# A causal mask carried by staircase rows in both passes over the scores, with the rows spread by transfers

## The chip, the cores and the metric

One core of one Trainium2 chip runs the whole program. The metric is the device time of one execution in microseconds (us), here the median of three runs. A profile of one further execution shows what each engine did: PE is TensorE, PEld its weight loads, DVE VectorE, ACT ScalarE, POOL GpSimd, SP SyncE, which issues most DMA transfers here. The core has 16 DMA engines.

## What is computed

A sandwich block over `x` of 16 batches, 512 tokens, 128 channels, 16 heads of 8 dimensions: normalise, causal attention with rotary embedding, normalise and add, then a mixture of 16 experts (two per token) beside a shared expert, normalise and add. The change touches the attention alone:

```python
q = apply_rope(q, cos, sin)
k = apply_rope(k, cos, sin)
att = jnp.einsum('bhqd,bhkd->bhqk', q, k) * (1.0 / math.sqrt(HS))
causal = jnp.tril(jnp.ones((Tx, Tx), bool))
att = jnp.where(causal[None, None, :, :], att, jnp.float32(-10000000000.0))
att = jax.nn.softmax(att, axis=-1)
y = jnp.einsum('bhqk,bhkd->bhqd', att, v)
```

## The kernel before

**Scores in two passes.** q and k of a head are split into three bf16 parts each, and the nine products of parts are laid out as 72 contraction rows (9 x 8 dimensions; `ROWS`). The first pass (steps `p`, lines 1554 to 1568) has queries on the output's partitions, and VectorE takes the maximum of each row (`mx`, line 1324). The maxima, negated and in three parts, become rows 72 to 74 of q (`ROWS` to `SROWS`), against rows of ones in k. The second pass (steps `s`, lines 1514 to 1528) has keys on the partitions and goes through 75 rows, so that a score leaves it with its query's maximum already subtracted; ScalarE takes the exponential into `prob` (tiles `values`, line 978); steps `v` (lines 1529 to 1538) multiply it with the values. The second pass and `v` leave out key blocks above the diagonal: key block `kb` of 128 keys meets the queries from `kb * 128` on, 512, 384, 256 or 128 columns.

**The mask.** Inside the 128 x 128 block on the diagonal the first pass masks by staircase rows: 43 more rows (75 to 117, up to `MROWS`) whose products add a large negative number wherever the key is later than the query, so the diagonal block is a matmul of its own through 118 rows (line 1566) and the rest one through 72 (line 1564). In the second pass GpSimd zeroes the later keys behind the exponential: a step `mask` for each group of four heads and each key block (line 890), which a `v` step waits for (line 1530).

**The staircase.** GpSimd builds it once in `stairs` (lines 803 to 815). It has to stand in q and k of both buffers (`qk4[:, 0..3]`, even and odd batches), for 16 heads x 4 blocks of 128 columns. Four steps `stairs` do that at the start, two on ScalarE (line 1045) and two on VectorE (line 1232), each writing 64 rows (from 64 on, `HALF_ROWS`) of one side of one buffer. SyncE waits for them (lines 682 to 684) before it lets the shuffles write rows 0 to 74 of that buffer.

**The order.** Each engine runs through the same list of steps and does those that are its own. `START` is the list before the first full iteration, `ORDER` one iteration, `DRAIN` the end. A step works on the batch of the iteration plus its offset: `s0.3` is unit 3 of group 0 of the current batch, `p12` a unit of the first pass of the next one, `@` gives another offset. The start of a batch is a chain: input tile (`xt`, line 657), statistics on VectorE, normalising on GpSimd, transposes and projections on TensorE, rotation on VectorE (`cos`) and GpSimd (`sin`, `R`), transposes (`T`), three parts on ScalarE, VectorE and GpSimd (`spread`), a store of the parts to DRAM (`parts_scratch`, line 707) and their shuffle back to q and k as 72 rows (lines 632 and 636, seven transfers for each half of the heads, the last of them a zero row, line 639). The first `p` waits for the shuffles of the low half.

**The shuffle's shapes.** A shuffle writes 24 rows, and its source has 8 as its outermost count:

```python
sp.dma_start(q4[e][rows, hs_, :],
             bass.AP(q_a.tensor, q_a.offset + at, [[NH * T, HS], [0, NPART], [1, NH // 2 * T]])
             ).then_inc(shuffled[e][half], 16)
```

Other transfers that the prediction names: `blank` fills spare rows in DRAM (line 615, 128 rows), `xt` and `parts_scratch` have 128 rows on both sides, the zero row 3 rows of 8 pieces of 1 KB, the expert weights `w2` (line 662, tile `front`) 88 rows and `w13` (line 669, tile `qk`) 112.

Of the kernel before, what the change touches and what calls it, by code (L numbers as in the profile page):

```python
# [23 lines left out]
MROWS = SROWS + -(-P // STAIR)  # L24
HALF_ROWS = 64
AHEAD, APART = 2.0 ** 34, 2.0 ** 46
# [37 lines left out]
def wait(eng, sem, value):  # L64
# [12 lines left out]
P2_N = len(P2_UNITS)  # L77
FOLDED = 3 * NPART
# [26 lines left out]
)  # L105
START = (
# [76 lines left out]
def program(nc, x, Wq, bq, Wk, bk, Wv, bv, Wp, bp, gate_w, gate_b, w1, b1, w3, b3, w2, b2,  # L183
# [17 lines left out]
    with ctx:  # L201
# [93 lines left out]
        k_stairs = sem("k_stairs")  # L295
        q_stairs = sem("q_stairs")
# [33 lines left out]
        masked = sem("masked")  # L330
# [18 lines left out]
        N_STAIR = 6  # L349
        N_W = 10 * 16  # L350
# [56 lines left out]
        def apart(eng):  # L407

            eng.sem_inc(waits_passed, 1)
# [186 lines left out]
        def _(sp):  # L596
# [43 lines left out]

            def body(i):
# [11 lines left out]
                if i > -4 and exists(i, 4):  # L653

                    wait(sp, xn_ready, i + 4)
                    apart(sp)
                    sp.dma_start(xt[:], x_v[i + 4]).then_inc(x_in, 16)
                if exists(i, 0):
                    maxima_in(i, e, 1)
# [17 lines left out]
                if exists(i, 2):  # L677

                    wait(sp, p2_scores, i * P2_N * NG + P2_N * NG // 2)
                    apart(sp)  # L680
                    if i < 0:
                        sp.wait_ge(k_stairs, i + 3)
                        sp.wait_ge(q_stairs, i + 3)
                        wait(sp, rows_filled, 16 * (i + 2))
                        sp.dma_start(k4[e][ROWS:SROWS, :, :], free_ap(onesb[0:NPART, :], [[0, NH * NT], [1, P]])).then_inc(rows_filled, 16)
                    sp.wait_ge(parts_out, 16 * (i + 3))
                    shuffle(i + 2, e, 0)
# [91 lines left out]
        def _(pool):  # L779
# [51 lines left out]
            def body(i):  # L831
                for step in steps_at(i, B):
# [53 lines left out]
                    elif step.what == "mask":  # L886

                        pool.wait_ge(exp_done, b * P2_N * NG + P2_N * step.group + (4, 8, 10, 11)[n])
                        apart(pool)
                        nc.gpsimd.affine_select(  # L890
                            out=prob[n][:, :, 0:P], in_=prob[n][:, :, 0:P], compare_op=ALU.is_ge, fill=0.0,
                            base=0, pattern=[[0, HG], [1, P]], channel_multiplier=-1).then_inc(masked, 1)
# [67 lines left out]
        def _(act):  # L960

            act.wait_ge(ident_ready, N_IDENT + N_STAIR)
            def body(i):
                for step in steps_at(i, B):
# [70 lines left out]
                    elif step.what == "X":  # L1035
                        act.wait_ge(x_transposed, b + 1)
                        wait(act, v_made, b - 2)
                        wait(act, qk_made, b - 2)
                        nc.scalar.activation(xnT[b % 3][:], unit[:, 0, :], ACT.Copy).then_inc(xnT_ready, 1)
                    elif step.what == "T":  # L1040
                        act.wait_ge(qk_transposed, b + 1)
                        wait(act, parts_out, 16 * b)
                        nc.scalar.activation(parts[:, :, 0, :], unit[:], ACT.Copy).then_inc(part1_ready, 1)
                    elif step.what == "stairs" and n % 2 == 1:
                        nc.scalar.activation(free_ap(qk4[HALF_ROWS:P, n - 1, 0, :], [[P, NH * NT], [1, P]]),
                                             free_ap(stairs[HALF_ROWS:P, 0, :], [[0, NH * NT], [1, P]]), ACT.Copy).then_inc(q_stairs, 1)
                    elif step.what == "second":
                        act.wait_ge(rest_ready, b + 1)
                        nc.scalar.activation(parts[:, :, 1, :], rest[:], ACT.Copy).then_inc(part2_ready, 1)
# [40 lines left out]
        def _(dve):  # L1090
# [128 lines left out]
            def body(i):  # L1219
                for step in steps_at(i, B):  # L1220
# [8 lines left out]
                    elif step.what == "stairs" and n % 2 == 0:  # L1229
                        if n == 0:  # L1230
                            dve.wait_ge(ident_ready, N_IDENT + N_STAIR)
                        nc.vector.tensor_copy(free_ap(qk4[HALF_ROWS:P, n + 1, 0, :], [[P, NH * NT], [1, P]]),
                                              free_ap(stairs[HALF_ROWS:P, 1, :], [[0, NH * NT], [1, P]])).then_inc(k_stairs, 1)
# [203 lines left out]
        def _(pe):  # L1437
# [10 lines left out]
            def body(i):  # L1448
                for step in steps_at(i, B):
# [64 lines left out]
                    elif step.what == "s":  # L1514
# [3 lines left out]
                        if n == 0 and g == 0 and b < 2:  # L1518
                            pe.wait_ge(rows_filled, 16 * (b + 1))
# [3 lines left out]
                        for k, h4 in enumerate(hs_):  # L1523
                            h = g * HG + h4
                            last = nc.tensor.matmul(score[SCORE_RING.buffer(b, step)][:, k * N:(k + 1) * N],  # L1525
                                                    k4[e][0:SROWS, h, kb * P:(kb + 1) * P], q4[e][0:SROWS, h, kb * P:T],
                                                    start=True, stop=True)
                        last.then_inc(p2_scores, 1)
                    elif step.what == "v":
                        pe.wait_ge(masked, (b * NG + g) * NT + n + 1)  # L1530
# [23 lines left out]
                    elif step.what == "p":  # L1554
                        if n % (P1_N // 2) == 0:
                            pe.wait_ge(shuffled[e][n // (P1_N // 2)], through(b, e, N_SHUFFLE))
# [193 lines left out]
```

## Time and profile before

| | |
|---|---|
| median of three runs | 1124.18 us (1123.86 to 1126.87) |
| the profiled execution's own time | 1123.36 us |
| its span, first to last instruction | 1121.4 us |
| TensorE busy | 1050.1 us, 94% |
| VectorE, ScalarE, GpSimd busy | 836.0, 745.7, 827.9 us |
| GpSimd's masking (line 890), 256 instructions | 162.2 us |
| second-pass matmuls (line 1525), 1024 | 230.2 us |

A busy time is the union of an engine's instructions. Matmuls are pipelined and each is drawn with its whole way through the array, so that busy shares of TensorE are an upper view; the distance from one start to the next is what a matmul costs in a stream. A DMA share of 1.00 means all 16 engines moving packets.

### The profile page before, as it was taken

To read this page: it belongs to the slowest core of one execution; us is meant where nothing else is said; L and a number is where in the kernel's file an instruction comes from. 1 tells how busy PE (TensorE), PEld (TensorE's weight loads), DVE (VectorE), ACT (ScalarE), POOL (GpSimd) and SP (SyncE) were. 2 spreads that over 40 slices of the span, in tenths; PEclk is the share of its full clock that TensorE was granted. 3 is DMA by queue.
4 is the path that set the end of the run, shared out by engine and by line. 5 is a ranking of instruction groups with operands and counts; after the bars stand their busy time and mean duration, and the time that the engine had idled before them with its cause. 6 is when DMAs were issued, how large, how long until landed. Compare 5 with 4: busy or idle time off the path is not lost.

```text
span 1121.4 us, 26491 instructions
## 1 busy us (share of the span) xinstructions
PE 1050.1 (94%) x8228; PEld 668.5 (60%) x8228; DVE 836.0 (75%) x2265; ACT 745.7 (66%) x1619; POOL 827.9 (74%) x976
## 2 busy tenths in 40 slices
PE   3479999999999999999999999999987999999996
PEld 2245565666656566665665656656453787777742
DVE  5488888788888887888888887786255777777644
ACT  5127778786787877878778787787723666666434
POOL 5646678788897888889788887666744676766757
PEclk8579999999999999999999999999988999999998
DMA  4333332314333142431424323241644444554386
GB/s 95 112 118 106 107 109 84 121 60 134 106 105 119 61 124 88 135 114 63 121 78 145 110 64 112 95 104 42 135 153 99 142 137 138 145 163 133 110 255 194
DMA packets 109747, 129.88 MB, mean 116 GB/s; under 512 B 17723, under 2 KB 90412, under 8 KB 105004
## 3 DMA queue, kind: packets, MB, share of 16 engines
q1 hardware_dynamic: 100908, 110.04, 33.8%
q0 software_dynamic: 8704, 18.17, 4.6%
q8 instruction: 69, 1.13, 0.4%
q14 instruction: 66, 0.54, 0.2%
HBM read 80.99 MB, written 45.50 MB: 113 GB/s over the span
## 4 chain that ended last, share of the span: by engine, by line
PE 77%; DVE 9%; issue 2%; POOL 1%; DMA 1%; ACT 1%; SPq 0%; POOLq 0%; DVEq 0%; ACTq 0%
PE heads_ps L1535 13%; PE score L1525 11%; PE wide L1677 8%; DVE mx L1324 7%; PE wide L1499 6%; PE wide L1564 6%; PE score L1511 4%; PE wide L1566 4%; PE wide L1660 3%; PE wide L1661 3%; PE score L1651 3%; PE wide L1598 2%; PE misc L1543 2%; PE wide L1590 1%; PE wide L1618 1%
## 5 line engine op out<-in xcount | busy, mean ns | idle before, releaser
L978 ACT ACTIVATE values<-score 128x512 f32<-128x512 f32 (+1 forms) x704 | 369.0, 558 | 91.1 <-PE score L1525 81.4
L1324 DVE TENSOR_REDUCE mx<-wide 128x2 f32<-128x1024 f32 (+3 forms) x384 | 387.7, 1040 | 46.9 <-PE wide L1566 44.0
L1525 PE MATMUL score<-qk 75*128 75x512 bf16 (+3 forms) x1024 | 230.2, 301 | 1.7 <-ACT values L978 0.9
L890 POOL TENSOR_SCALAR_AFFINE_SELECT values<-values 128x512 f32<-128x512 f32 x256 | 162.2, 644 | 89.1 <-ACT values L978 88.8
L935 POOL DMA_INDIRECT token_scratch<-spread,e_id x144 | 137.9, 957 | 70.8 <-issue 52.8
L1564 PE MATMUL wide<-qk 72*128 72x384 bf16 (+2 forms) x768 | 167.9, 279 | 8.8 <-DVE mx L1324 5.4
L1535 PE MATMUL heads_ps<-values 128*32 128x512 f32 (+3 forms) x2048 | 175.4, 443 | 0.2 <-POOL values L890 0.2
L1566 PE MATMUL wide<-qk 118*128 118x128 bf16 x1024 | 170.4, 222 | 2.6 <-DVE mx L1324 1.5
L879 POOL DMA_INDIRECT sorted_scratch<-zr,places x128 | 135.1, 1056 | 48.9 <-issue 26.2
L1525 PEld LDWEIGHTS score<-qk 75*128 75x128 bf16 x1024 | 84.7, 98 | 90.4 <-ACT values L978 47.2
L1564 PEld LDWEIGHTS wide<-qk 72*128 72x128 bf16 x768 | 75.8, 99 | 64.5 <-DVE mx L1324 19.2
L1566 PEld LDWEIGHTS wide<-qk 118*128 118x128 bf16 x1024 | 93.4, 99 | 31.5 <-issue 8.9
L1677 PE MATMUL wide<-qk,xnT 128*128 x288 | 108.9, 460 | 0.4 <-ACT xnT L1057 0.4
L1499 PE MATMUL wide<-hT,sw_sb 128*128 128x512 f32 (+1 forms) x192 | 92.4, 605 | 1.5 <-DVE s_h L1260 1.5
L1535 PEld LDWEIGHTS heads_ps<-values 128*32 128x32 f32 x2048 | 48.7, 109 | 60.7 <-issue 44.4
L1392 DVE SCALAR_TENSOR_TENSOR s_h<-s_th,wide 128x176 f32<-128x176 f32 x144 | 48.6, 337 | 48.0 <-ACT s_th L1074 47.3
L1074 ACT ACTIVATE s_th<-wide 128x176 f32<-128x176 f32 x144 | 45.7, 317 | 46.4 <-PE wide L1677 46.4
L900 POOL TENSOR_TENSOR front<-front,sin_sb 128x256 f32<-128x256 f32 x64 | 50.2, 789 | 17.9 <-DVE front L1301 17.9
L1651 PEld LDWEIGHTS score<-ident,s_th 128*88 128x88 f32 x288 | 35.3, 123 | 39.6 <-issue 24.5
L1660 PE MATMUL wide<-front,e_aT 88*128 x288 | 55.9, 275 | 0.0
L1661 PE MATMUL wide<-front,e_aT 89*128 x288 | 55.7, 274 | 0.0
L1063 ACT ACTIVATE e_aT<-score 88x256 f32<-88x256 f32 x144 | 54.7, 380 | 0.7 <-PE score L1651 0.7
(192 smaller groups left out, 1990.3 us busy)
## 6 DMA issues: line engine op xcount, KB each, us to landing
qk<-parts_scratch SPq DMA_DIRECT2D x192, 192.0 KB
parts_scratch<-spread SPq DMA_DIRECT2D x16, 768.0 KB, 7.3
qk<-sorted_scratch SPq DMA_DIRECT2D x144, 66.5 KB
front<-token_scratch SPq DMA_DIRECT2D x16, 512.0 KB, 4.8
xt<-attn_x SPq DMA_DIRECT2D x16, 256.0 KB, 7.6
xr<-attn_x SPq DMA_DIRECT2D x16, 256.0 KB, 8.2
x_scratch<-z SPq DMA_DIRECT2D x16, 256.0 KB, 6.2
shared_scratch<-s_out SPq DMA_DIRECT2D x16, 256.0 KB, 7.8
```

The lines of the kernel that those rows point to most:

```text
L879: nc.gpsimd.indirect_dma_start(out=sorted_d[:, :], out_offset=bass.IndirectOffsetOnAxis(ap=places[e][:, n:n + 1], axis=0), in_=zr[e][:, n ...
L890: nc.gpsimd.affine_select(out=prob[n][:, :, 0:P], in_=prob[n][:, :, 0:P], compare_op=ALU.is_ge, fill=0.0, base=0, pattern=[[0, HG], [1, P] ...
L935: nc.gpsimd.indirect_dma_start(out=token_d[:, :], out_offset=bass.IndirectOffsetOnAxis(ap=e_id[j][:, k:k + 1], axis=0), in_=e_y[j][:, k, : ...
L978: nc.scalar.activation(free_ap(prob[kb][:, hs_[0], :], [[1, N * len(hs_)]]), score[SCORE_RING.buffer(b, step)][:, 0:N * len(hs_)], ACT.Exp ...
L1324: nc.vector.tensor_reduce(mx[:, h0:h0 + len(hs_), j:j + 1], src, axis=AX.X, op=ALU.max).then_inc(p1_max, 1)
L1499: nc.tensor.matmul(unit[0:m, part, :], w[:, at:at + m], hT[:], start=True, stop=True).then_inc(done, 1)
L1525: last = nc.tensor.matmul(score[SCORE_RING.buffer(b, step)][:, k * N:(k + 1) * N], k4[e][0:SROWS, h, kb * P:(kb + 1) * P], q4[e][0:SROWS, ...
L1535: last = nc.tensor.matmul(heads_ps[32 * h4:32 * h4 + 32, n * P:T], vext[e][:, n, g * HG + h4, :], prob[n][:, h4, :], start=(n == 0), stop= ...
L1564: nc.tensor.matmul(o[:, 0:j * P], q4[e][0:ROWS, h, j * P:L], k4[e][0:ROWS, h, 0:j * P], start=True, stop=True)
L1566: last = nc.tensor.matmul(o[:, j * P:L], q4[e][0:MROWS, h, j * P:L], k4[e][0:MROWS, h, j * P:L], start=True, stop=True)
L1660: nc.tensor.matmul(o, e_aT[k % 2][0:HALF, 0, :], w2_sb[0:HALF, expert, 0, :], start=True, stop=False)
L1677: nc.tensor.matmul(wide[k % 2][:, 0, 0:2 * INTER], e_xT[k % 2][:], w13_sb[:, of[BG + k], :], start=True, stop=True).then_inc(e_up, 1)
```

## The change

The constants: all 128 rows take part, 53 of them staircase rows (75 to 127). The step lists lose every `mask` and `stairs` step and are otherwise the same word for word.

```diff
-MROWS = SROWS + -(-P // STAIR)
+MROWS = P
 HALF_ROWS = 64
-AHEAD, APART = 2.0 ** 34, 2.0 ** 46
+LAID = 2
+AHEAD, APART = 2.0 ** 24, 2.0 ** 51
...
+P2_LAST = [max(n for n, (kb, _) in enumerate(P2_UNITS) if kb == k) for k in range(NT)]
...
-    "s0.0 v3.1@-1 mask2.1 s0.1 p18@0 s0.2 p19@0 s0.3 v3.2@-1 v3.3@-1 p20@0 s0.4 s0.5 rnormal heads3@-1 p21@0 "
...
+    "s0.0 v3.1@-1 s0.1 p18@0 s0.2 p19@0 s0.3 v3.2@-1 v3.3@-1 p20@0 s0.4 s0.5 rnormal heads3@-1 p21@0 s0.6 s0.7 p22@0 "
...
```

ScalarE lays the staircase rows of q and k for the first two heads of the even buffer, before its first step:

```diff
             act.wait_ge(ident_ready, N_IDENT + N_STAIR)
+            for side in range(2):
+                nc.scalar.activation(free_ap(qk4[HALF_ROWS:P, side, 0, :], [[P, LAID * NT], [1, P]]),
+                                     free_ap(stairs[HALF_ROWS:P, side, :], [[0, LAID * NT], [1, P]]), ACT.Copy).then_inc(stairs_set, 1)
...
-                    elif step.what == "stairs" and n % 2 == 1:
-                        nc.scalar.activation(free_ap(qk4[HALF_ROWS:P, n - 1, 0, :], [[P, NH * NT], [1, P]]),
-                                             free_ap(stairs[HALF_ROWS:P, 0, :], [[0, NH * NT], [1, P]]), ACT.Copy).then_inc(q_stairs, 1)
...
-                    elif step.what == "stairs" and n % 2 == 0:
-                        if n == 0:
-                            dve.wait_ge(ident_ready, N_IDENT + N_STAIR)
-                        nc.vector.tensor_copy(free_ap(qk4[HALF_ROWS:P, n + 1, 0, :], [[P, NH * NT], [1, P]]),
-                                              free_ap(stairs[HALF_ROWS:P, 1, :], [[0, NH * NT], [1, P]])).then_inc(k_stairs, 1)
```

SyncE spreads them to the other 14 heads of the even buffer and then to all 16 of the odd one. It issues the first set ahead of its first round and the second, behind a wait for the first, in round -3:

```diff
+            def constant_rows(e):
+
+                h = 0 if e else LAID
+                for side in range(2):
+                    sp.dma_start(qk4[SROWS:P, 2 * e + side, h:NH, :].rearrange("p h t -> p (h t)"),
+                                 free_ap(qk4[SROWS:P, side, 0, :], [[0, (NH - h) // LAID], [1, LAID * T]])).then_inc(rows_filled, 16)
+                sp.dma_start(k4[e][ROWS:SROWS, :, :], free_ap(onesb[0:NPART, :], [[0, NH * NT], [1, P]])).then_inc(rows_filled, 16)
+
+            sp.wait_ge(stairs_set, 2)
+            constant_rows(0)
...
+                if i == -3:
+                    sp.wait_ge(rows_filled, N_ROWS)
+                    constant_rows(1)
...
-                    if i < 0:
-                        sp.wait_ge(k_stairs, i + 3)
-                        sp.wait_ge(q_stairs, i + 3)
-                        wait(sp, rows_filled, 16 * (i + 2))
-                        sp.dma_start(k4[e][ROWS:SROWS, :, :], free_ap(onesb[0:NPART, :], [[0, NH * NT], [1, P]])).then_inc(rows_filled, 16)
```

SyncE's rows at the start, before (tile names as in the code; behind them the sizes, rows first), from the transfer `blank` to the first shuffle:

```order
L615 DMA sorted_scratch<-blank 128x16x133
L657 DMA xt<-attn_x 128x4x128
L707 DMA parts_scratch0<-spread 128x6x512
L657 DMA xt<-attn_x 128x4x128
L685 DMA qk4<-onesb 3x64x128
L632 DMA qk4<-parts_scratch0 24x1x4096
```

The same place in the changed kernel:

```order
L613 DMA sorted_scratch<-blank 128x16x133
L643 DMA qk4<-qk4 53x7x1024 x2
L645 DMA qk4<-onesb 3x64x128
L666 DMA xt<-attn_x 128x4x128
L643 DMA qk4<-qk4 53x8x1024 x2
L645 DMA qk4<-onesb 3x64x128
L714 DMA parts_scratch0<-spread 128x6x512
L666 DMA xt<-attn_x 128x4x128
L630 DMA qk4<-parts_scratch0 24x1x4096
```

Two pairs of transfers with 53 rows now stand ahead of the store of the first batch's parts; one of them ahead of batch 1's input tile.

TensorE's second pass, its wait at `v` and its new wait at the first `p`:

```diff
-                        if n == 0 and g == 0 and b < 2:
-                            pe.wait_ge(rows_filled, 16 * (b + 1))
...
-                            last = nc.tensor.matmul(score[SCORE_RING.buffer(b, step)][:, k * N:(k + 1) * N],
-                                                    k4[e][0:SROWS, h, kb * P:(kb + 1) * P], q4[e][0:SROWS, h, kb * P:T],
+                            o, at = score[SCORE_RING.buffer(b, step)][:, k * N:(k + 1) * N], kb * P
+                            if N > P:
+                                nc.tensor.matmul(o[:, P:N], k4[e][0:SROWS, h, at:at + P], q4[e][0:SROWS, h, at + P:T],
+                                                 start=True, stop=True)
+                            last = nc.tensor.matmul(o[:, 0:P], k4[e][0:MROWS, h, at:at + P], q4[e][0:MROWS, h, at:at + P],
                                                     start=True, stop=True)
...
-                        pe.wait_ge(masked, (b * NG + g) * NT + n + 1)
+                        pe.wait_ge(exp_done, (b * NG + g) * P2_N + P2_LAST[n] + 1)
...
+                        if n == 0 and b < 2:
+                            pe.wait_ge(rows_filled, N_ROWS * (b + 1))
```

TensorE at the start of the second group of heads in the first iteration, before (`misc` is the transposed output of the group ahead, `score` the second pass, `wide` the first):

```order
L1543 MATMUL misc<-ident,oT 128x128 x4
L1525 MATMUL score<-qk 128x512
L1564 MATMUL wide<-qk 128x384
L1566 MATMUL wide<-qk 128x128
L1564 MATMUL wide<-qk 128x384
L1566 MATMUL wide<-qk 128x128
L1525 MATMUL score<-qk 128x512
```

The same place in the changed kernel:

```order
L1540 MATMUL misc<-ident,oT 128x128 x4
L1521 MATMUL score<-qk 128x384
L1523 MATMUL score<-qk 128x128
L1563 MATMUL wide<-qk 128x384
L1565 MATMUL wide<-qk 128x128
L1563 MATMUL wide<-qk 128x384
L1565 MATMUL wide<-qk 128x128
L1521 MATMUL score<-qk 128x384
L1523 MATMUL score<-qk 128x128
```

Each second-pass matmul of more than 128 columns has become two; the neighbours are the same. GpSimd's list loses the 256 selects:

```diff
-                    elif step.what == "mask":
-
-                        pool.wait_ge(exp_done, b * P2_N * NG + P2_N * step.group + (4, 8, 10, 11)[n])
-                        apart(pool)
-                        nc.gpsimd.affine_select(
-                            out=prob[n][:, :, 0:P], in_=prob[n][:, :, 0:P], compare_op=ALU.is_ge, fill=0.0,
-                            base=0, pattern=[[0, HG], [1, P]], channel_multiplier=-1).then_inc(masked, 1)
```

## Rows read from the trace of the kernel before

**Rows 1.** The page: busy times, the chain by engine, one costly group

```profile
PE 1050.1 (94%) x8228; PEld 668.5 (60%) x8228; DVE 836.0 (75%) x2265; ACT 745.7 (66%) x1619; POOL 827.9 (74%) x976
...
PE 77%; DVE 9%; issue 2%; POOL 1%; DMA 1%; ACT 1%; SPq 0%; POOLq 0%; DVEq 0%; ACTq 0%
...
L1525 PEld LDWEIGHTS score<-qk 75*128 75x128 bf16 x1024 | 84.7, 98 | 90.4 <-ACT values L978 47.2
```

**Rows 2.** By stretches: us, busy by engine (instructions), clock, DMA share, GB/s

```profile
0.00:75.00 75.00, 35.87 (x147) 22.36 (x147) 43.34 (x80) 22.04 (x12) 44.38 (x64) 0.66 0.39 107
...
304.00:350.00 46.00, 45.79 (x414) 28.70 (x407) 38.87 (x92) 35.88 (x70) 39.26 (x49) 1.00 0.34 105
```

**Rows 3.** Line 890, the masks: ns min/median/max; who waited (us, times)

```profile
L890 POOL TENSOR_SCALAR_AFFINE_SELECT values<-values x256: 624/634/1617, 85.3 to 808.5; 128x512 f32<-128x512 f32 x128
...
  PEld heads_ps L1535: 5.1, 16
```

**Rows 4.** Timeline of TensorE from 503 us: start, us drawn, line, shapes

```profile
503.19 0.33 PE L1564 MATMUL wide<-qk 72*128 72x384 bf16 x1
503.35 0.22 PE L1566 MATMUL wide<-qk 118*128 118x128 bf16 x1
503.41 0.38 PE L1616 MATMUL wide<-bp_rows,share 128*128 128x512 bf16 x1
503.63 1.05 PE L1618 MATMUL wide<-wp,yT 128*128 128x128 f32 x8
```

**Rows 5.** Timeline of the start, 5 to 72 us, all engines

```profile
5.34 7.03 ACT L1045 ACTIVATE qk<-stairs 64x8192 bf16<-64x8192 bf16 x1 [3.27 <-POOL stairs L807]
...
8.49 2.29 DVE L1232 COPY qk<-stairs 64x8192 bf16<-64x8192 bf16 x1
8.66 2.22 POOL L820 TENSOR_SCALAR vareps<-mv 128x4 f32<-128x4 f32 x1 [3.35 <-issue]
...
12.13 0.43 SPq L615 DMA_DIRECT2D sorted_scratch<-blank  x1
...
21.35 5.79 POOL L900 TENSOR_TENSOR front<-front,sin_sb 128x256 f32<-128x256 f32 x4 [7.11 <-DVE front L1301]
...
22.49 2.70 DVE L1232 COPY qk<-stairs 64x8192 bf16<-64x8192 bf16 x1
...
41.52 0.69 SPq L632 DMA_DIRECT2D qk<-parts_scratch  x1
...
51.84 0.48 PE L1564 MATMUL wide<-qk 72*128 72x384 bf16 x1 [2.72 <-DMA qk<-zero_row]
...
62.73 0.72 POOL L900 TENSOR_TENSOR front<-front,sin_sb 128x256 f32<-128x256 f32 x1
...
71.29 0.23 POOL L820 TENSOR_SCALAR vareps<-mv 128x4 f32<-128x4 f32 x1 [0.91 <-DVE mv L1126]
```

**Rows 6.** By stretches: 128, 24, 88, 112 and 128 rows moving

```profile
38.70:40.70 2.00, 0.98 (x3) 0.26 (x1) 1.39 (x3) 0.00 (x0) 0.00 (x0) 0.50 1.05 345
44.50:50.00 5.50, 1.09 (x4) 0.72 (x4) 0.00 (x0) 0.60 (x1) 5.17 (x6) 0.50 0.50 165
743.00:747.00 4.00, 4.00 (x42) 2.65 (x42) 3.90 (x6) 3.55 (x7) 4.00 (x5) 1.00 0.80 167
787.00:791.00 4.00, 3.62 (x20) 1.22 (x21) 1.80 (x10) 2.80 (x6) 3.53 (x5) 0.75 1.18 271
14.50:17.00 2.50, 1.72 (x6) 1.26 (x6) 0.00 (x0) 0.60 (x1) 0.00 (x0) 0.50 1.07 226
```

**Rows 7.** DMA from 58.98 to 59.34 us, a part of the zero row

```profile
DMA packets 10, 0.01 MB, mean 23 GB/s; under 512 B 2, under 2 KB 10, under 8 KB 10
...
q1 hardware_dynamic: 10, 0.01, 6.7%
```

**Rows 8.** DMA issues from 0 to 60 us: count, KB each, us to landing

```profile
sorted_scratch<-blank SPq DMA_DIRECT2D x1, 1064.0 KB, 7.6
...
parts_scratch<-spread SPq DMA_DIRECT2D x1, 768.0 KB, 3.8
```

**Rows 9.** DMA from 38.6 to 41 us in 40 slices, GB/s

```profile
GB/s 239 375 393 375 427 341 410 393 375 393 375 427 341 393 393 375 427 341 410 393 375 393 375 410 324 341 375 290 256 222 222 256 222 154 171 239 239 231 179 222
```

More of the change, by code:

```diff
@@ L294, in program @@
         rows_filled = sem("rows_filled")
-        k_stairs = sem("k_stairs")
-        q_stairs = sem("q_stairs")
+        stairs_set = sem("stairs_set")
         x_in = sem("x_in")
@@ L329, in program @@
         exp_done = sem("exp_done")
-        masked = sem("masked")
         pv_done = sem("pv_done")
@@ L349, in program @@
         N_STAIR = 6
+        N_ROWS = 3 * 16
         N_W = 10 * 16
```

23 rows, old and new, of tables (ORDER, START) are left out of this document.

## The prediction

> **What bounds the kernel now.** I read the page first. TensorE is busy for 94% of the span and holds 77% of the chain that ended last; GpSimd, which loses its masking, holds 1% of it [rows 1]. So a microsecond taken from GpSimd is worth something only where TensorE waits for it, and a microsecond added to TensorE is worth about itself. Then the table by stretches [rows 2]: from 304 to 350 us TensorE is busy 45.79 of 46 us at the full clock of 2.4 GHz, and that picture holds in the eleven stretches from 166 to 672 us. In the first 75 us it is busy for 35.87 us at a mean grant of 0.66. The start is the one long stretch in which TensorE stands idle, and its length is set by a chain through SyncE and the transfers. The change touches both stages: TensorE's stream in the middle, and transfers at the start.
>
> **The masking that goes.** 256 selects of 634 ns (median) leave GpSimd, about 165 us of an engine that is off the path. What waited for them: the loads of TensorE's `v` steps 5.1 us, in 16 waits [rows 3], and the matmuls themselves hardly at all. That is the whole of what can be gained there: 0 to 5 us, and I take 2, since a load that waits is partly covered by the matmul still streaming ahead of it. ScalarE loses nothing and gains nothing in the middle.
>
> **The matmuls that are added.** The diagonal block of a score now goes through 128 rows instead of 75, the rest through 75. Each score for key block 0 to 2 becomes two matmuls: 16 batches x 16 heads x 3 = 768 more, each with a load. More rows cost nothing by themselves: a 118-row matmul of 128 columns starts the next one 0.06 us later, from 503.35 to 503.41 [rows 4], in line with its columns. The columns stay the same in sum. The first pass already shows the split form: 384 columns at 72 rows, then 128 at 118 rows, take from 503.19 to 503.41, 0.22 us, both loads included, and the 512-column matmul behind them takes from 503.41 to 503.63, the same 0.22 us. The view resolves 0.01 us, so a split costs 0 to 0.01 us, 0 to 8 us for 768. I take the lower half, 3 us, because part of the scores wait for ScalarE anyway and a few ns vanish there. If this cover failed and each added load of 98 ns [rows 1] stood bare, it would be 75 us (rival three).
>
> **The staircase at the start: what is removed.** Two copies of 64 x 8192 on ScalarE (7.03 us for the first) and two on VectorE (2.29 and 2.70 us) go. The VectorE ones also held up GpSimd: `vareps`, 0.23 us at 71.29, took 2.22 us beside the first, and four `sin` steps took 5.79 us beside the second, where four of the 0.72 us at 62.73 would be 2.9 [rows 5]. That is 2.0 + 2.9, about 5 us off the chain that makes the first batch's q and k. It counts only if nothing else is later.
>
> **The staircase at the start: what is added.** ScalarE lays two heads in two activations of 1024 elements, an eighth of 7.03 us each, so about 1 us, done before 8 us. Then SyncE issues four large transfers, from SBUF to SBUF. The order shows where: the first pair and a row of ones stand right behind the transfer `blank`, and the second pair, behind a wait for the first, ahead of the first batch's `parts` store. By size: 53 rows x 14 heads x 1 KB x 2 sides = 1.52 MB in 742 pieces of 2 KB, then 53 x 16 x 1 KB x 2 = 1.74 MB in 848 pieces.
>
> How fast that is depends on how many of the 16 DMA engines a transfer runs on, and the trace shows this for four shapes [rows 6, 7]. Transfers with 128 rows on both sides fill all engines: share 1.05 (packets overlap a little, so full reads as slightly over one). The shuffles, 24 rows from a source whose outermost count is 8, sit at 0.50: eight engines, and though SyncE issues one every 0.7 us they never spread to the other eight, so it is always the same ones. The w2 load with 88 rows sits at 0.80, which against 1.05 to 1.18 for full ones (1.18 for the 112-row load) is 11 to 12 engines. And the zero row, 3 rows of 8 pieces, runs on single engines: in the window of 0.36 us its eight 1 KB packets go one behind the other at 23 GB/s. One rule fits all: the number of engines is the largest up to 16 that divides the outermost count of both sides: 16 for 128, 8 for 24 and 8, 11 for 88, 3 for 3. **53 is a prime**, so by that rule each of the four transfers runs on one engine, always the same one.
>
> The Trainium skill states this rule in "DMA: Bandwidth & Descriptors", section "Why a DMA increments its semaphore by 16 and not by 1": the engine count is the largest number up to 16 that divides the slowest dimension of both sides, and a transfer of 127 partitions gets one. The trace agrees for 128, 24 with 8, 88 and 3; no run shows a prime above 16. By it the sum is the one that follows; without it, it is that of rival one.
>
> The rate of one engine: 23 GB/s for 1 KB packets from SBUF to SBUF [rows 7], 165 / 8 = 20.6 for the 8 KB shuffles [rows 6], 427 / 16 = 26.7 in the best slice of the `parts` store [rows 9]. Pieces of 2 KB should do a bit better than 1 KB; I take 24 and keep 20.6 to 26.7.
>
> The start is then, in the trace's time: `blank`, issued at 12.13, lands 7.6 us later at 19.7 [rows 5, 8], so the engine is free at about 19. First copies 1.52 / 24 = 63.3 us, to 82.3. SyncE, which waits for them, issues the second pair: 1.5 us until it flows (`parts`, 0.79 MB, takes 3.8 us to land [rows 8], of which 2.3 at 345 GB/s [rows 6]), 83.8; 1.74 / 24 = 72.4 us, to 156.2. Behind SyncE's wait stand the input tile of batch 2, the `parts` store of batch 0 and every shuffle; the input tile of batch 1 stands behind the first copies on the engine itself and lands at about 83; GpSimd's normalising of batch 1 waits for that and stands ahead of its last steps on batch 0's parts, so `parts` is issued some 7 us later. That is well inside the second copies, so a sixteenth of `parts` queues behind them: 2.1 us of its own and 0.6 to land, 158.9. From there it is as before: the first shuffle was issued at 41.52, and TensorE's first `p` matmul started at 51.84, released by the zero row's transfer [rows 5]: 10.3 us. So it starts at 169.2 instead of 51.84: **117.4 us later**. All later work hangs on this matmul; the 5 us won above are hidden in it. TensorE's clock is already at 1.2 GHz there (0.50 from 38.70 to 40.70 [rows 6]), and I take it to be so again, so it adds nothing.
>
> Sum against the profiled execution's 1123.36 us (the median is 1124.18, 0.07% above): + 117.4 + 3 - 2 = **1242 us**. With 26.7 GB/s the two copies take 122 us in place of 135.7, and with the masks worth 5 and the split nothing: 1222. With 20.6 GB/s they take 158 us, and with a split at 8 and no gain: 1272.
>
> **Rivals.** One, the transfers spread over all or nearly all engines (14 engines with four rows or fewer each would do). For it: nothing here has shown a prime count. Against it: 24 rows on eight engines and 88 on eleven, where any spreading by pieces would take all. Then 1.52 MB at 226 GB/s, the rate of full transfers of 0.5 KB packets [rows 6], is 6.7 us, the second pair 7.7; they are through by 35 us, about when `parts` is issued, and the 5 us of the removed copies count: 1123.4 - 5 + 3 - 2 = 1119 us, faster by 0.4%; it decides as soon as both pairs take under some 25 us together. Its range is 1114 to 1127. The Trainium skill, same page, section "Where 436 GB/s comes from", gives 435 GB/s as the ceiling for copies inside SBUF; by it all four would take an estimated 7.5 us and the sum be the same 1119 us.
>
> Two, one engine for each transfer but not the same one for both sides. Then each pair takes half: 19 + 31.7 + 1.5 + 36.2 + 2.7 + 10.3 = 101.4, less 51.84 is 49.6, in all about 1174 us. Against it: the shuffles stay on eight.
>
> Three, the added loads stand bare: 75 us on top, 1314 us. Against it: the pairs above [rows 4].
>
> **How the numbers follow.** The forecast has 0.85, rival one 0.09, two 0.03, three 0.03. The range takes the forecast's bounds, 1222 to 1272, and some 10 us either way for the steps behind the first `p` that may find their inputs ready sooner, or an engine slowed by reading and writing the same ports: 1212 to 1284. That leaves out the rivals and a little of the forecast, 0.2. A measurement here can tell 0.3% from no change. Faster by more: about half of rival one, 0.05; within: 0.04; slower: 0.91.
>
> **What would show it.** In the profile after: TensorE empty from about 20 to 169 us, DMA share near 0.06 there (one engine in sixteen); the four transfers landing 60 to 75 us after their issue; the input tile of batch 1 landing after 80 us; from the first `p` on, the same trace as before, stretch by stretch, with at most 0.5 us more in each batch. Wrong it is if the copies land within 10 us, or if TensorE's batches get longer than 48 us.

## The result

The changed kernel takes 1239.48 us (median of 8 runs, 1237.18 to 1240.05) beside 1125.26 us of the kernel before: a ratio of 1.1013, 95% interval 1.1001 to 1.1025, **114 us slower**. The forecast was 1242 us in 1212 to 1284. The profiled execution took 1238.6 us with a span of 1236.6.

The page of the changed kernel, in the lines that answer to [rows 1]: busy us (share) and instructions of TensorE and GpSimd, then the chain that ended last.

```profile
PE 1048.0 (85%) x8996; PEld 703.7 (57%) x8996; DVE 837.6 (68%) x2263; ACT 734.2 (59%) x1619; POOL 667.1 (54%) x720
...
PE 73%; DVE 10%; SPq 8%; DMA 5%; POOL 2%; issue 1%; ACT 1%; POOLq 0%; DVEq 0%; ACTq 0%
```

TensorE has 768 more matmuls and as many loads, and its matmuls are busy for no longer; GpSimd lost its masks. What is new is at the other end of the chain: SyncE's queue and the transfers, 13% of it, where they were 1% [rows 1].

By stretches, as in [rows 2]: length, busy us of PE, PEld, DVE, ACT, POOL (instructions), granted clock as a share of 2.4 GHz, DMA share, GB/s.

```profile
0.00:75.00 75.00, 9.71 (x40) 5.96 (x40) 8.64 (x21) 5.50 (x6) 14.25 (x36) 0.64 0.19 52
20.00:163.00 143.00, 7.35 (x27) 5.66 (x28) 8.28 (x30) 3.27 (x4) 18.62 (x20) 0.51 0.12 43
415.00:461.00 46.00, 45.83 (x462) 30.13 (x461) 40.32 (x92) 35.69 (x69) 30.75 (x33) 1.00 0.32 101
```

The middle is as full as before (45.83 of 46 us, 45.79 in [rows 2]) at the full clock. From 20 to 163 us TensorE does 7 us of work at a mean grant of 0.51, the 1.2 GHz level for nearly all of it, and the DMA engines are at 0.12 (the stretch takes in the store of `parts` and its shuffles; while the first pair flows, the share is 0.07, below). The start is where the time went, and its timeline says how (SyncE's queue, with one row each of VectorE and TensorE): start, length, engine, line, and in brackets the idle time ahead with what ended it.

```profile
12.60 25.30 SPq L643 DMA_DIRECT2D qk<-qk  x2
37.94 31.35 SPq L645 DMA_DIRECT2D qk<-onesb  x1
69.42 4.96 SPq L666 DMA_DIRECT2D xt<-attn_x  x1
...
79.04 27.82 SPq L643 DMA_DIRECT2D qk<-qk  x2
...
79.85 0.87 DVE L1123 BATCH_NORM_STATS2 st<-xt 128x6 f32<-128x128 f32 x4 [61.62 <-DMA xt<-attn_x]
...
106.90 31.86 SPq L645 DMA_DIRECT2D qk<-onesb  x1
138.89 7.12 SPq L714 DMA_DIRECT2D parts_scratch<-spread  x1
...
152.07 0.72 SPq L630 DMA_DIRECT2D qk<-parts_scratch  x1
...
162.97 0.48 PE L1563 MATMUL wide<-qk 72*128 72x384 bf16 x1 [3.62 <-DMA qk<-zero_row]
```

The first `p` matmul starts at 162.97 us in place of 51.84 [rows 5]: 111.1 us later. SyncE passes its wait for the first pair at 79.04, the second pair follows, the `parts` store behind it lands at 152.07, and 10.9 us later TensorE begins (10.3 before). The DMA view of 25 to 75 us gives the rate, 25 or 26 GB/s in 39 of its 40 slices:

```profile
DMA packets 756, 1.31 MB, mean 26 GB/s; under 512 B 131, under 2 KB 131, under 8 KB 756
...
q1 hardware_dynamic: 756, 1.31, 6.8%
```

6.8% of 16 engines is one engine (6.25% and a little overlap), and it moves 26 GB/s.

### The profile page after: what moved, and what is told of

Same layout as the page of the kernel before. It is cut to its first block, busy times and chain, and to the rows that moved or that the text cites. A ratio compares the mean times of both kernels' runs of the same rounds, so it can differ in the third digit from the quotient of the medians.

```text
span 1236.6 us, 27514 instructions
## 1 busy us (share of the span) xinstructions
PE 1048.0 (85%) x8996; PEld 703.7 (57%) x8996; DVE 837.6 (68%) x2263; ACT 734.2 (59%) x1619; POOL 667.1 (54%) x720
## 4 chain that ended last, share of the span: by engine, by line
PE 73%; DVE 10%; SPq 8%; DMA 5%; POOL 2%; issue 1%; ACT 1%; POOLq 0%; DVEq 0%; ACTq 0%
PE heads_ps L1532 12%; DVE mx L1320 7%; PE wide L1676 7%; PE score L1521 6%; PE wide L1495 6%; PE wide L1563 6%; SPq L643 4%; PE wide L1565 4%; PE score L1523 4%; PE score L1507 3%; DMA qk<-onesb 3%; PE wide L1659 3%; PE wide L1660 3%; SPq L645 3%; PE score L1650 3%; PE wide L1597 2%
## 5 line engine op out<-in xcount | busy, mean ns | idle before, releaser
L1521 PE MATMUL score<-qk 75*128 75x384 bf16 (+2 forms) x768 | 184.4, 275 | 1.3 <-ACT values L982 0.9
L1565 PE MATMUL wide<-qk 128*128 128x128 bf16 x1024 | 170.2, 222 | 2.5 <-DVE mx L1320 1.4
L1523 PE MATMUL score<-qk 128*128 128x128 bf16 x1024 | 168.2, 219 | 0.3
L1521 PEld LDWEIGHTS score<-qk 75*128 75x128 bf16 x768 | 74.0, 98 | 84.9 <-ACT values L982 44.5
L1584 PE MATMUL wide<-ident,xn 128*128 128x128 f32 x64 | 11.2, 303 | 129.1 <-POOL xn L836 129.1
L1565 PEld LDWEIGHTS wide<-qk 128*128 128x128 bf16 x1024 | 93.1, 99 | 15.8 <-issue 8.9
L1123 DVE BATCH_NORM_STATS2 st<-xt 128x6 f32<-128x128 f32 x64 | 13.8, 279 | 122.1 <-DMA xt<-attn_x 122.1
L1523 PEld LDWEIGHTS score<-qk 128*128 128x128 bf16 x1024 | 91.1, 98 | 7.3 <-issue 5.0
L827 POOL TENSOR_SCALAR vareps<-mv 128x4 f32<-128x4 f32 x32 | 7.4, 231 | 155.4 <-DVE mv L1127 151.9
L1584 PEld LDWEIGHTS wide<-ident,xn 128*128 128x128 f32 x64 | 7.6, 155 | 130.8 <-issue 128.8
```

Of the source, the lines that this page charges most:

```text
L1521: nc.tensor.matmul(o[:, P:N], k4[e][0:SROWS, h, at:at + P], q4[e][0:SROWS, h, at + P:T], start=True, stop=True)
L1523: last = nc.tensor.matmul(o[:, 0:P], k4[e][0:MROWS, h, at:at + P], q4[e][0:MROWS, h, at:at + P], start=True, stop=True)
L1565: last = nc.tensor.matmul(o[:, j * P:L], q4[e][0:MROWS, h, j * P:L], k4[e][0:MROWS, h, j * P:L], start=True, stop=True)
```

## The experiments

Ten kernels, in three groups. Runs 47, 48 and 51 ask for the rule, `start53`, `start48`, `staged` and `nomask` take the change apart, and the `late` ones move the transfers in SyncE's order. `rows47`, `rows51`, `start53` and `late53` have one run each, which is enough for differences of tens of us; the others have six or twelve.

### One row fewer, one engine or sixteen: rows48, rows47, rows51

The staircase needs 43 rows, the others of the 53 are zeros, so their number can be chosen.

```diff
-MROWS = P
+MROWS = SROWS + 48          # or 47, or 51
-    sp.dma_start(qk4[SROWS:P, 2 * e + side, h:NH, :]...,
-                 free_ap(qk4[SROWS:P, side, 0, :], ...))
+    sp.dma_start(qk4[SROWS:MROWS, 2 * e + side, h:NH, :]...,
+                 free_ap(qk4[SROWS:MROWS, side, 0, :], ...))
```

> The changed kernel with 48 constant rows in place of 53 (MROWS = SROWS + 48; the staircase needs 43 of them, the others are zeros). If the count of engines follows the rule (the largest divisor up to 16: 48 gives 16), the first pair, 1.38 MB, takes about 6 us and the second, 1.57 MB, about 7 us at the 226 GB/s of full transfers; SyncE is through with both before it stores the first parts, TensorE's first p matmul starts at 47 to 53 us, and what is left is the split and the masks: 1119 to 1128 us. If copies from SBUF to SBUF are slow in themselves, whatever their row count, 48 of 53 parts of the 111 us stay: about 1228 us. If it is SyncE's wait for the first pair that costs, and not the engines, some 10 us or more stay with the copies fast: 1135 us or more.

> The changed kernel with 47 constant rows, one fewer than the run with 48. By the rule of divisors 47 is prime and gets one engine: at 25.6 GB/s 1.35 MB take 53 us and 1.54 MB 60 us, in place of 59 and 68, so the first p matmul starts some 14 us before that of the changed kernel, near 149 us, and the time is about 1224 us. If the number of rows only matters in size, it is that of 48 rows, about 1133 us, with the first p near 57 us.

> The changed kernel with 51 constant rows, 3 x 17. By the rule of divisors 3 engines: at 3 x 25.6 = 77 GB/s the first pair, 1.46 MB, takes 19 us and the second, 1.67 MB, 22 us; parts queues behind the second on these engines, the first p matmul starts at 76 us or so, about 24 us later than before: 1151 us. If only a prime falls back to one engine and any composite spreads over all 16, the time is that of 48 rows: 1134 us, first p at 58 us. SyncE's issues should then take 7 to 10 us each with three engines, if it is held up by their queues: 25 to 32 us with one, 1 to 4 us with sixteen.

Measured: 48 rows 1133.82 us (ratio to the kernel before 1.0076, 1.0062 to 1.0091), 47 rows 1225.18, 51 rows 1165.65. **One row less than 48 costs 91 us.** The timeline of the run with 47 rows:

```profile
13.23 24.69 SPq L643 DMA_DIRECT2D qk<-qk  x2
37.97 24.58 SPq L645 DMA_DIRECT2D qk<-onesb  x1
...
150.94 0.48 PE L1563 MATMUL wide<-qk 72*128 72x384 bf16 x1 [3.56 <-DMA qk<-zero_row]
```

And of the run with 48:

```profile
12.60 3.38 SPq L643 DMA_DIRECT2D qk<-qk  x2
16.02 1.73 SPq L645 DMA_DIRECT2D qk<-onesb  x1
17.89 3.12 SPq L666 DMA_DIRECT2D xt<-attn_x  x1
29.95 1.31 SPq L643 DMA_DIRECT2D qk<-qk  x2
...
30.54 0.87 DVE L1123 BATCH_NORM_STATS2 st<-xt 128x6 f32<-128x128 f32 x4 [12.31 <-DMA xt<-attn_x]
...
38.05 0.65 SPq L714 DMA_DIRECT2D parts_scratch<-spread  x1
...
46.32 0.74 SPq L630 DMA_DIRECT2D qk<-parts_scratch  x1
...
57.60 0.48 PE L1563 MATMUL wide<-qk 72*128 72x384 bf16 x1 [4.00 <-DMA qk<-zero_row]
```

51 rows, by their timeline, lie between:

```profile
13.91 9.11 SPq L643 DMA_DIRECT2D qk<-qk  x2
23.05 11.62 SPq L645 DMA_DIRECT2D qk<-onesb  x1
...
93.91 0.48 PE L1563 MATMUL wide<-qk 72*128 72x384 bf16 x1 [3.67 <-DMA qk<-zero_row]
```

The DMA views while the first pair flows, with 51 rows from 24 to 36 us, and with 48 from 21 to 26:

```profile
DMA packets 382, 0.78 MB, mean 65 GB/s; under 512 B 3, under 2 KB 3, under 8 KB 382
...
q1 hardware_dynamic: 382, 0.78, 19.7%
```

```profile
DMA packets 420, 0.74 MB, mean 148 GB/s; under 512 B 34, under 2 KB 69, under 8 KB 420
...
q1 hardware_dynamic: 420, 0.74, 107.2%
```

19.7% is three of sixteen engines (18.8% and a little overlap), 107.2% is all of them: 47 (6.6% from 20 to 60 us) and 53 run on one, 51 on three, 48 on sixteen. The Trainium skill's rule of the largest divisor up to 16 ("DMA: Bandwidth & Descriptors", section "Why a DMA increments its semaphore by 16 and not by 1") holds in all four.

Two of these expectations missed in size. With 51 rows I had 1151 us, from three times 25.6 GB/s and the first `p` at 76 us; it comes at 93.91. Three engines together move 65 GB/s (62 with the second pair), 22 each, and that rate is worth some 9 of the 18 us: 1.46 and 1.67 MB take 49 us at it, where I had 41. For the rest the trace shows where, but not why: SyncE's issue of `parts` took until 76.34, only then did the DMA rate rise (43 GB/s from 74 to 76 us, 198 from 76 to 78), and the store landed at 82.98.

With 48 rows I had the first `p` at 47 to 53 us and 1119 to 1128 us; it is at 57.60. Sixteen engines move 148 GB/s with the first pair and 172 with the second, and not the 226 of [rows 6]; the DMA view from 32 to 38 us:

```profile
DMA packets 524, 1.03 MB, mean 172 GB/s; under 512 B 19, under 2 KB 19, under 8 KB 524
```

So the copies reach further and get in the way twice. The input tile of batch 1 lands behind the first pair: VectorE waits for it until 30.54, where it went on without a pause before:

```profile
25.22 0.87 DVE L1122 BATCH_NORM_STATS2 st<-xt 128x6 f32<-128x128 f32 x4
```

And `parts`, issued at 38.05, lands 8.3 us later behind the second pair (3.8 in [rows 8]). SyncE's wait for the first pair, until 29.95, may have a share in this, since it moves the second pair to where `parts` needs the engines; it was not tried by itself.

### The start alone: start53 and start48

The kernel before with masks and single score matmuls kept, and only the staircase spread as in the change, with 53 rows or 48: the four steps `stairs` and SyncE's waits for them are gone, ScalarE lays two heads, and SyncE issues as in the changed kernel.

```diff
-MROWS = SROWS + -(-P // STAIR)
+MROWS = SROWS + 53          # or 48
+LAID = 2
...
+            sp.wait_ge(stairs_set, 2)
+            constant_rows(0)
...
+                if i == -3:
+                    sp.wait_ge(rows_filled, N_ROWS)
+                    constant_rows(1)
```

> The kernel before with its staircase spread by transfers of 53 rows as in the change, masks and single score matmuls as before. If the start alone carries the loss, the first p matmul starts near 163 us as in the changed kernel and the time is that of the changed kernel less the split's and the masks' 3.4 us: about 1234 us. If the loss needs the split matmuls or the missing masks, it is nearer 1125 us.

> The kernel before with its staircase spread by transfers of 48 rows, and nothing else of the change: masks and single score matmuls as before. By the rule of divisors the copies are done by about 36 us and the engine copies removed from VectorE and ScalarE give back up to 5 us before the first p matmul: 1118 to 1123 us. If something else is later in the start (the wait for the first pair on SyncE, the input tiles behind it), no gain or a small loss: 1123 to 1130 us.

Measured: 1237.01 us with 53 rows, 1129.65 with 48 (ratio 1.0046, 1.0029 to 1.0063), first `p` at 165.77 and 57.55. The loss of the change is there in full without a single split matmul, so the start alone carries it. (The first `p` of this one run is 2.8 us later than in the changed kernel, and the time 3 us above the expected 1234; no run explains that.) With 48 rows this kernel fell in its second case: no gain yet, since the copies collide as above.

### The second pass alone: staged and nomask

`staged` has the changed second pass and the old start; `nomask` is the kernel before with the masks taken out and nothing put in, so that its second pass is not causal and only its time is read.

Both lose every step `mask` and wait for the exponential in its place:

```diff
-                        pe.wait_ge(masked, (b * NG + g) * NT + n + 1)
+                        pe.wait_ge(exp_done, (b * NG + g) * P2_N + P2_LAST[n] + 1)
```

`staged` also has the 128 rows, the two constants and the split of the change:

```diff
-MROWS = SROWS + -(-P // STAIR)
+MROWS = P
...
+                            if N > P:
+                                nc.tensor.matmul(o[:, P:N], k4[e][0:SROWS, h, at:at + P], q4[e][0:SROWS, h, at + P:T],
+                                                 start=True, stop=True)
+                            last = nc.tensor.matmul(o[:, 0:P], k4[e][0:MROWS, h, at:at + P], q4[e][0:MROWS, h, at:at + P],
                                                     start=True, stop=True)
```

> The changed kernel's second pass (split score matmuls over 128 rows, no masks), with the staircase laid by VectorE and ScalarE as before. The forecast's small terms, +3 for 768 split matmuls and -2 for the masks, give 1124 us; the 4 us that the changed kernel loses behind its first p matmul, if they are the split's, give 1127 us; loads standing bare would give about 1198 us.

> The kernel before with the 256 masks of GpSimd left out and nothing in their place (so the second pass is not causal here; the time is read for that alone). The forecast has 2 us for them, bounds 0 and 5: 1121 us (1118 to 1123). The difference of the kernel with split matmuls and no masks to this one is then the price of the split: 3 us by the forecast, 0 to 8. If GpSimd's masks cost nothing at all, 1123 us and the split is what that other kernel loses.

Measured beside 1124.62 us of the kernel before: `staged` 1127.99 (ratio 1.0024, 1.0012 to 1.0035), `nomask` 1122.44 (0.9983, 0.9971 to 0.9996). The masks cost 2.2 us (0.4 to 3.3 by the interval), the split 5.6 us by the medians and 4.6 by the ratios, which is 6 to 7 ns for each of 768. Where it lies shows in the distance between `parts` stores four batches apart, in the timeline of SyncE's queue. Before, without masks, and with the split:

```profile
209.04 0.37 SPq L707 DMA_DIRECT2D parts_scratch<-spread  x1
...
398.91 0.37 SPq L707 DMA_DIRECT2D parts_scratch<-spread  x1
```

```profile
209.68 0.37 SPq L707 DMA_DIRECT2D parts_scratch<-spread  x1
...
399.54 0.37 SPq L707 DMA_DIRECT2D parts_scratch<-spread  x1
```

```profile
209.49 0.37 SPq L707 DMA_DIRECT2D parts_scratch<-spread  x1
...
400.52 0.37 SPq L707 DMA_DIRECT2D parts_scratch<-spread  x1
```

189.87, 189.86 and 191.03 us: 47.47 us for a batch with or without masks, 47.76 with the split. So the split costs 0.29 us in each batch (an estimated 4.6 us in sixteen), and taking the masks out gives **nothing in the middle**; from 209 us to the last store, at 683.30 and 683.90 us, it is the same (474.26 and 474.22 us). The wait that I had priced did not go, it changed its name. The loads of the `v` steps with their idle time and its releasers, before and in `nomask`:

```profile
L1535 PEld LDWEIGHTS heads_ps<-values 128*32 128x32 f32 x2048 | 48.7, 109 | 60.7 <-issue 44.4 <-POOL values L890 5.1
L1528 PEld LDWEIGHTS heads_ps<-values 128*32 128x32 f32 x2048 | 48.6, 108 | 59.5 <-issue 41.0 <-ACT values L971 7.0
```

Instead of 5.1 us for GpSimd's mask [rows 3] they wait 7.0 us for ScalarE's exponential, which was the step ahead of it. The 2.2 us lie behind the batches. In the two traces the last `parts` store is 0.6 us later without masks, and yet the span is 1.8 us shorter (1119.6 and 1121.4), so it is gained behind 683 us, where attention runs out. A part of it goes with TensorE's granted clock there, before and in `nomask`:

```profile
800.00:900.00 100.00, 86.74 (x510) 58.61 (x509) 57.43 (x215) 44.87 (x122) 57.85 (x57) 0.90 0.42 119
```

```profile
800.00:900.00 100.00, 83.18 (x518) 57.53 (x507) 58.63 (x221) 45.26 (x126) 52.26 (x50) 0.95 0.44 121
```

That is one execution of each, and why the clock differs is not shown.

### The order of issue: late48, late48s, late53

The input tile of batch 1 goes first, and the second pair behind batch 0's shuffles.

```diff
-            sp.wait_ge(stairs_set, 2)
-            constant_rows(0)
-
             def body(i):
...
                     sp.dma_start(xt[:], x_v[i + 4]).then_inc(x_in, 16)
                 if i == -3:
-                    sp.wait_ge(rows_filled, N_ROWS)
-                    constant_rows(1)
+                    sp.wait_ge(stairs_set, 2)
+                    constant_rows(0)
...
                     shuffle(i + 2, e, 1)
+                if i == -2:
+                    sp.wait_ge(rows_filled, N_ROWS)
+                    constant_rows(1)
```

> The kernel before with its staircase spread by transfers of 48 rows (masks and single score matmuls as before), the input tile of batch 1 issued ahead of the first pair and the second pair behind the shuffles of batch 0. If the 5 us that the spread of 48 rows still loses are its collisions (batch 1's input tile behind the first pair, the first parts store behind the second), they go, and the 5 us of the removed engine copies come back: first p at 46 to 48 us, 1118 to 1120 us. If it is the copies' own rate of some 145 GB/s that holds the start, it stays near 1129 us.

> The changed kernel (split score matmuls, no masks) with 48 constant rows, the input tile of batch 1 issued ahead of the first pair and the second pair behind the shuffles of batch 0. If start and second pass add up, it is the 1118.2 us of the same start with the old second pass and 3.4 us for splits less masks: 1121 to 1123 us, still under the kernel before. If the masks or the splits interact with the start, it differs from that by 2 us or more.

> The changed kernel with its 53 rows, but the same order of issue: input tile of batch 1 first, second pair behind the shuffles of batch 0. If one engine works the pieces in turn and SyncE is held while its queue is full, the first pair ends near 79 us, the first p matmul starts near 92 us (+40), and the second pair's 68 us then stand ahead of batch 1's parts: batch 1 about 91 us late, 1123 + 91 + 3 = about 1218 us. If only what stands ahead of the first p matmul counts, 1123 + 40 + 3 = 1167 us.

`late48` (masks and single matmuls as before): **1118.22 us beside 1123.83, ratio 0.9951 (0.9933 to 0.9968)**. `late48s` (the change itself with 48 rows in this order): 1121.06 beside 1123.71, ratio 0.9982 (0.9969 to 0.9994). `late53`: 1232.70. Timeline of `late48`:

```profile
31.37 0.38 SPq L717 DMA_DIRECT2D parts_scratch<-spread  x1
...
46.03 0.48 PE L1570 MATMUL wide<-qk 72*128 72x384 bf16 x1 [3.51 <-DMA qk<-zero_row]
```

The first `p` is 5.8 us earlier than before: what the removed engine copies give, once no copy stands ahead of what the first batch needs. The trace shows the two terms of the prediction and one that it left out. Beside [rows 5], `vareps` takes 0.23 us in place of 2.22; the four `sin` steps take 3.73 in place of 5.79, so 2.1 us less and not 2.9; and between them GpSimd's wait is 4.87 us in place of 7.11. Together that is the 6.3 us by which `parts` is issued earlier (31.37 and 37.67). In the third term TensorE's granted clock has a part, as its projections of batch 0 show, before and here:

```profile
16.19 3.75 PE L1598 MATMUL wide<-wqkv,xnT 128*128 128x256 f32 x8 [0.78 <-ACT xnT L1039]
```

```profile
13.73 1.97 PE L1604 MATMUL wide<-wqkv,xnT 128*128 128x256 f32 x8 [0.78 <-ACT xnT L1053]
```

From 14.2 to 19.9 us the grant is 0.50 before, the 1.2 GHz level, and 1.00 here; ahead of the step in front of them TensorE had stood idle for 2.60 us before, and for 0.73 here. This kernel beats the kernel before and the changed one. And of `late53`:

```profile
94.67 33.85 SPq L643 DMA_DIRECT2D qk<-qk  x2
...
128.56 33.78 SPq L645 DMA_DIRECT2D qk<-onesb  x1
...
162.47 4.98 SPq L714 DMA_DIRECT2D parts_scratch<-spread  x1
...
173.81 0.72 SPq L630 DMA_DIRECT2D qk<-parts_scratch  x1
```

Here the first `p` starts at 95.72 already, and yet only 7 us are won: batch 1's `parts` can be issued only at 162.47, and its shuffles start at 173.81, 105.3 us after their 68.49 in the kernel before. 1123.7 + 105.3 + 3.4 = 1232.4. I had 91 us there and left out what the shuffles of batch 0, 12 transfers of 192 KB just ahead of the second pair, take of that engine's time; that they make up the other 14 us is argued from their place, not tried apart (the DMA rate falls to the 25 GB/s of the pair alone only at about 104 us, 10 us behind its issue). On one engine the copies have to be paid wherever they stand.

## Why the prediction held, and where it did not

The sum by its steps, for every kernel in which the first `p` sets the start: shift of the first `p` against 51.84 us, and 3.4 us (`staged` less before) where the second pass is the changed one, on top of the median of the kernel before that ran beside it.

| kernel | first `p` at | shift | second pass | sum | measured |
|---|---|---|---|---|---|
| changed | 162.97 | +111.1 | +3.4 | 1239.8 | 1239.5 |
| start53 | 165.77 | +113.9 | | 1237.7 | 1237.0 |
| rows47 | 150.94 | +99.1 | +3.4 | 1226.3 | 1225.2 |
| rows51 | 93.91 | +42.1 | +3.4 | 1169.3 | 1165.7 |
| rows48 | 57.60 | +5.8 | +3.4 | 1133.8 | 1133.8 |
| start48 | 57.55 | +5.7 | | 1130.3 | 1129.7 |
| late48s | 45.65 | -6.2 | +3.4 | 1120.9 | 1121.1 |
| late48 | 46.03 | -5.8 | | 1118.0 | 1118.2 |

- **All later work hangs on the first `p`**: right. The sums meet the measured times within 1.2 us, but for the single run with 51 rows (3.6).
- **53 is a prime, so one engine, always the same**: right, shown by 47 against 48 rows, by 51 on three engines, and by the share of one engine (6.8%) while both transfers of a pair were under way.
- **The shift, +117.4**: measured +111.1. What was mis-sized is the rate: 24 GB/s taken, 26 measured, close to the upper end (26.7) that I had from the `parts` store [rows 9]. By the rate alone the two pairs take 125 us in place of 136, 10 us less. Some 4 us of that came back: the first pair was through at 79.0, where 77.5 follows from 26 GB/s; `parts` landed some 2 us later than the sum's terms then give, at 152.07; and from there to the first `p` it took 10.9 us, not 10.3.
- **SyncE on the way**: missed in one step. I had `parts` issued some 7 us behind the first pair and only its sixteenth queued behind the second. In fact SyncE's own issue instructions stood still, 25 to 32 us each. When the second of them ended, at 69.3 us, the engine had worked off an estimated 1.3 of the pair's 1.52 MB (26 GB/s from the landing of `blank` at 19.4); `xt` of batch 1 went out at 69.42 and `parts` at 138.89. Most of `parts` flowed when its own issue ended, at 146.01 (26 GB/s from 144 to 146 us, 281 from 146 to 148), and at about that time the second pair too must have been through (an estimated 147 us at 26 GB/s). The hold and the queue on the one engine end together, which is why the sum still fits; the two were not tried apart. What the hold costs a kernel whose other transfers avoid that engine, no run here shows.
- **TensorE's clock adds nothing**: right for the first `p`, which is drawn with 0.48 us before and after, with a grant of 0.50 ahead of it in both. Earlier in the start the clock does differ, and that is part of what the removed copies give.
- **The 5 us of the removed copies, hidden**: right, and `late48` brings them out: 5.8 us, of which the prediction had two terms of three.
- **The split, +3 (0 to 8)**: measured 4.6 to 5.6, 6 to 7 ns for each, inside the 0 to 10 of [rows 4] but above what I took. The reason for the lower half, "a few ns vanish there", has nothing for it in the runs; as the bare price is known no better than 0 to 10 ns, they do not rule it out either.
- **The masks, -2 (0 to -5)**: measured -2.2, yet not for the reason given: the wait for GpSimd became one for ScalarE in the middle, and the gain is behind the last batches, so that the number is luck. The two small terms make +3.4 in place of +1.
- **Rival one, spread over all engines, 1119 us**: its case, `rows48`, takes 1133.8. The step that failed is "6.7 us at the 226 GB/s of full transfers": 226 was `blank`, from SBUF to DRAM with 128 rows, and a copy inside SBUF on 48 rows moves 148 to 172 GB/s, so that the second pair is still under way when `parts` is issued. Had the engine count been otherwise, I would have been off by 15 us, and on the wrong side.
- **Rivals two and three**: the lone engine at 26 GB/s rules out the one, 6 to 7 ns for a split with its load the other.
- **The sum**: that 1242 meets 1239.5 so closely is in part luck. The shift was 6.3 us too long and the small terms 2.4 us too short, and the kernel before, beside the changed one, took 1.9 us more than the execution that the sum starts from.

## What to carry to other kernels

Look at the outermost count of a transfer's two sides before its bytes: 47, 51, 48 rows gave one, three and sixteen engines, and one row moved the kernel by 91 us. Pad to a multiple of 16 where the rows are spare, as here. A transfer that nobody waits for yet still stands ahead of others, on its engines and in its issuer's queue, so issue first what the chain needs next; that order was worth some 11 us between `start48` and `late48`. And before pricing a wait that goes, name what is late next: here ScalarE's exponential stood right behind the mask.

## What was not expected of the hardware

- **Issuing a transfer can hold the issuer.** SyncE's rows of 0.4 to 1 us became 25.30 us for a pair on one engine, 9.11 on three and 3.38 on sixteen, and the next small transfer waited another 31.35, 11.62 and 1.73. Everything behind it in SyncE's program waits with it. How many pieces fit in ahead was not measured.
- **Copies inside SBUF do not scale with engines.** One engine moved 26 GB/s, three 62 to 65, sixteen 148 to 172: 26, some 21 and some 10 for each. The Trainium skill ("SBUF — State Buffer", section "Door 1: The DMA port swizzle") says that rows 64 to 127 reach 8 of 16 ports, and that 8 ports have an asymptote of about 218 GB/s. What the sixteen moved lies below it, and far below the 435 GB/s that the prediction cited from the Trainium skill; whether the ports, shared by reading and writing, are the reason was not tried, since no run here moved the rows.
